# Cutting the token chains of a fused graph, mixer, attention and expert kernel into four groups

**Trace summary.** How to read it: one execution, slowest core, us unless ns; L and a number is a source line. 1 busy time by engine, 2 the same in 40 slices (tenths; PEclk the granted TensorE clock), 3 DMA queues, 4 the chain that set the end, 5 groups by cost and what they waited for, 6 DMA issues and landing times.

```text
span 923.9 us, 18107 instructions
## 1 busy us (share of the span) xinstructions
PE 860.0 (93%) x6596; PEld 788.3 (85%) x6596; DVE 672.1 (73%) x1112; ACT 576.5 (62%) x940; POOL 350.4 (38%) x184
## 2 busy tenths in 40 slices
PE   5999999999999999999999999998999678689997
PEld 3899999999999999999999998898877355378996
DVE  4677777777777777777777777768485655667776
ACT  2566666666666666666666667787776444644332
POOL 2355555555555555555555554444344300000000
PEclk8999999999999999999999999999999779769999
DMA  4200100000000000000010000000000000000000
GB/s 146 84 8 21 21 13 7 21 21 12 9 21 21 13 7 21 21 13 7 21 21 11 9 21 19 12 14 15 7 12 1 1 1 1 1 1 1 7 6 12
DMA packets 25179, 15.72 MB, mean 17 GB/s; under 512 B 22210, under 2 KB 23860, under 8 KB 24890
## 3 DMA queue, kind: packets, MB, share of 16 engines
q1 hardware_dynamic: 25146, 15.29, 6.6%
HBM read 11.91 MB, written 3.38 MB: 17 GB/s over the span
## 4 chain that ended last, share of the span: by engine, by line
PE 78%; DVE 12%; ACT 4%; issue 3%; DMA 1%; DVEq 0%; POOL 0%; SPq 0%; ACTq 0%
PE ps L359 37%; PE ps L348 8%; PE ps L368 7%; PE ps L369 7%; PE ps L370 7%; PE ps L725 2%; PE ps L713 1%; DVE buf_r L1171 1%; DVE buf L1451 1%; DVE n_tok L1561 1%; PE ps L576 1%; PE ps L714 1%; PE ps L340 1%; DVE buf L1189 1%; PE ps L486 1%
## 5 line engine op out<-in xcount | busy, mean ns | idle before, releaser
L1052 POOL TENSOR_TENSOR buf<-buf,mean_a 128x900 f32<-128x900 f32 x170 | 331.8, 1952 | 377.5 <-ACT buf L802 370.0
L359 PE MATMUL ps<-gcn_sb,buf 113*128 113x150 f32 x2736 | 391.0, 295 | 7.6 <-DVE buf_r L1171 6.8
L359 PEld LDWEIGHTS ps<-gcn_sb,buf 113*128 113x128 f32 x2736 | 361.0, 190 | 9.6 <-DVE buf_r L1171 7.9
L1171 DVE TENSOR_TENSOR buf_r<-ps,buf_r 128x450 fp32r<-128x450 f32 x342 | 212.9, 626 | 94.6 <-ACT buf_r L786 94.4
L802 ACT ACTIVATE buf<-ps,c,bn_t 128x900 f32<-128x900 f32 x171 | 188.4, 1102 | 108.5 <-PE ps L370 108.2
L786 ACT ACTIVATE buf_r<-ps 128x450 fp32r<-128x450 f32 x342 | 187.0, 548 | 94.9 <-PE ps L359 94.7
L1189 DVE TENSOR_REDUCE buf<-buf 128x900 f32 (+1 forms) x171 | 184.7, 1080 | 2.5 <-POOL buf L1052 2.2
L1176 DVE TENSOR_SCALAR buf<-ps 113x512 f32<-113x512 f32 x140 | 96.6, 690 | 74.5 <-PE ps L348 74.5
L368 PE MATMUL ps<-buf_r,w1g_h 128*128 128x450 f32 x342 | 143.5, 420 | 1.3 <-ACT buf L802 1.3
L369 PE MATMUL ps<-buf_r,w1g_h 128*128 128x450 f32 x342 | 125.6, 367 | 0.0
L370 PE MATMUL ps<-buf_r,w1g_l 128*128 128x450 f32 x342 | 124.9, 365 | 0.0
(11 more groups left out here) (188 smaller groups left out, 628.1 us busy)
## 6 DMA issues: line engine op xcount, KB each, us to landing
gx_rows<-gx_parts SPq DMA_DIRECT2D x22, 126.6 KB, 3.7
buf_g<-gx_rows SPq DMA_DIRECT2D x43, 63.3 KB
moe_sb<-moe SPq DMA_DIRECT2D x1, 2064.0 KB, 10.6
x_tile<-x SPq DMA_DIRECT2D x22, 84.4 KB, 3.5
buf_g<-gx_rows SPq DMA_DIRECT2D x43, 42.2 KB
tail_sb<-tail SPq DMA_DIRECT2D x1, 1269.5 KB, 6.2
buf_g<-gx_rows SPq DMA_DIRECT2D x43, 21.1 KB
gcn_sb<-gcn SPq DMA_DIRECT2D x1, 586.0 KB, 4.2
```

The lines of the kernel that those rows point to most:

```text
L359: mm = pe.matmul(g_ps[:, v, at:at + 2 * V], h1[:, par, b, :], g("mix", BR)[:, b % 2 * 2 * V:(b % 2 + 1) * 2 * V], start=(k == 0), stop=(k ...
L1052: pool.tensor_tensor(split(h2w[:, s % 2, :], SF), split(h2[:, s % 2, :], SF), mean_a[:].rearrange("p (a v) -> p a v", a=1).to_broadcast([P ...
L1171: dve.tensor_tensor(gl[:, par, cols], g_ps[:, v, :], gh[:, par, cols].bitcast(F32), ALU.subtract).then_inc(g_ready, 1)
```

**Old kernel.**

| what | value |
|---|---|
| median of 3 runs | 925.31 us (925.3 to 926.57) |
| the profiled execution, its time | 925.78 us |
| its span | 923.9 us |
| TensorE busy | 860.0 us (93%) |
| VectorE, ScalarE, GpSimd busy | 672.1, 576.5, 350.4 us |
| mean granted TensorE clock | 0.964 |
| chain that ended last, by engine | TensorE 78%, VectorE 12%, ScalarE 4%, issue 3% |

**Task.**

```python
def layer(x, A, W, b, g, be, m, v, relu):          # three of these, 3 -> 128 -> 128 -> 64
    x = einsum('btvc,co->btvo', x, W)
    x = einsum('uv,btvo->btuo', A, x) + b
    x = (x - m) * (g * rsqrt(v + 1e-5)) + be
    return relu(x) if relu else x
h = layer(layer(layer(x))).mean(axis=2)            # [32, 64, 64]: 32 sequences of 64 tokens

# mixer: layernorm, in_proj, conv of 3 taps, silu, cumsum along a sequence, gate, out_proj; then an MLP
h = h + attn_block(layernorm(h))
# causal attention (4 heads, 2 of keys and values), then experts
x = layernorm(h); x = x + attention(rmsnorm(x)) @ wo.T
flat = rmsnorm(x); probs = softmax(flat @ router_w.T)   # top 2 of 8, gates made to sum to one
for e in range(8):                                      # every token goes through every expert
    out += weights[:, e:e+1] * ((silu(flat @ w1[e].T) * (flat @ w3[e].T)) @ w2[e].T)
h = h + x + out
```

**Patch.** The tokens go in four groups of 4 tiles instead of two halves of 8. A group's whole chain, from the last graph layer to the router's gates, is cut into units numbered 0 to 59. Groups 0, 1 and 2 begin at steps 5, 60 and 115 of the written-out frame steps, one unit per step; what is left of group 2 and all of group 3 are placed between expert blocks. Buffers exist twice (two lanes), each group uses one PSUM bank, and its matmuls are as wide as 256 tokens where they were 512. Now 40 steps run in the loop and 131 are written out. In the written-out steps VectorE instead of ScalarE does the second half of layer 0's ReLU. TensorE's waits in layer 0 and the mix are now one per bank. The dummy matmuls are gone; the expert blocks are all written out; the expert sums move from VectorE to GpSimd, and outputs are stored per chunk.

```diff
-LOOP = NSTEP // STEPS - 4
+LOOP = 5
-WARM = (16, 16, 20)
+NG = TILES // GT
+BASES = (5, 60, 115)
+LAST_UNIT = 59
+LANES = 2
+def units_beside(s):
+    return [(g, s - base) for g, base in enumerate(BASES) if 0 <= s - base <= LAST_UNIT]
+def units_in_tail(k):
+    first = REST - BASES[2]
+    out = [(2, first + k)] if 0 <= k <= LAST_UNIT - first else []
+    return out + [(3, u) for u in range(LAST_UNIT + 1) if 3 + u * 9 // 8 == k]
...
# TensorE, a frame step
-                    if not steps or s + 1 < steps:
-                        pe.wait_ge(h1_ready[0], at + s + 2)
-                        pe.wait_ge(h1_ready[1], at + s + 2)
...
-                        layer0(s + 2)
-                    pe.wait_ge(g_ready, 2 * (at + s + 1))
+                        layer0(s + 2, at + s + 2)
...
-                        mix((s + 1) % 2)
+                        mix((s + 1) % 2, 2 * (at + s))
...
                     if steps:
-                        beside(s)
+                        for g, u in units_beside(s):
+                            unit(g, u)
...
# TensorE, after the frames
+            for j in range(MOE_BLOCKS + LAG):
+                if j < MOE_BLOCKS:
+                    up(j)
+                while done < MOE_BLOCKS and done + down_lag(done) <= j:
+                    down(done)
+                    for grp, u in units_in_tail(done):
+                        unit(grp, u)
+                    done += 1
...
# ScalarE, a frame step
-                        if steps and s + 2 >= 4:
-                            h1_relu_rest(at + s + 2, s % 2)
...
-                    if steps and s:
-                        beside(s - 1)
+                    if steps:
+                        beside(s)
                     h2_relu(at + s, s % 2)
...
# VectorE, a frame step
-                    if not steps:
+                    if not steps or s + 4 < steps:
                         h1_relu(at + s + 4, s % 2)
...
# VectorE, after the frames
+            for j in range(MOE_BLOCKS + LAG):
+                if j < MOE_BLOCKS:
+                    hidden(j)
+                c, left = divmod(j - LAG, NHB)
+                if left == NHB - 1 and c >= 0:
+                    weigh(c, 0)
+                if left == 0 and 0 < c:
+                    weigh(c - 1, 1)
+                for k, u in units_in_tail(j - LAG):
+                    unit(k, u)
+            weigh(CHUNKS - 1, 1)
...
# GpSimd, after the frames
+            def expert_sum(c):
+                two = slice(CHUNK * c, CHUNK * (c + 1))
+                pool.wait_ge(eo_gated, CHUNK * (c + 1))
+                pool.wait_ge(resid_ready, c * CHUNK // GT + 1)
+                n = NE * C // 2
+                while n >= C:
+                    link(pool.tensor_tensor(eo[:, :, 0:n], eo[:, :, 0:n], eo[:, :, n:2 * n], ALU.add))
+                    n //= 2
+                pool.tensor_tensor(y_tok[:, two, :], eo[:, :, 0:C], h_tok[:, two, :], ALU.add).then_inc(out_ready, 1)
```

More of the change, by code:

```diff
@@ L256, in program @@
[L256 to L263, removed]
@@ L351, in layer0, with mix @@
                         mm.then_inc(h1_summed, 1)
-            def mix(par):
+            def mix(par, free=None):
                 for b in range(BLOCKS):
                     v, k = divmod(b, BLOCKS // 2)
+                    if free is not None and k == 0:
+                        pe.wait_ge(g_ready, free + v + 1)
                     at = k // 2 * TRIO + k % 2 * V
@@ L402, in tile @@
                             pe.wait_ge(rows_loaded[half], LOADS * (i + j + 1))
-                        layer0(s + 2)
-                    pe.wait_ge(g_ready, 2 * (at + s + 1))
+                        layer0(s + 2, at + s + 2)
                     if not steps or s + 1 < steps:
-                        mix((s + 1) % 2)
+                        if steps and s + 2 == steps:
+                            for half in range(2):
+                                pe.wait_ge(h1_ready[half], at + s + 2)
+                        mix((s + 1) % 2, 2 * (at + s))
+                    else:
+                        pe.wait_ge(g_ready, 2 * (at + s + 1))
                     pe.wait_ge(h2_ready, at + s + 1)
@@ L445, in mixer_xc @@
[L445 to L457, removed]
@@ L493, in queries, with queries_keys @@
-            def queries(d, par, bank):
+                mm.then_inc(fc2_summed[g % LANES], 1)
+            def queries_keys(g, par):
                 if par == 0:
-                    pe.wait_ge(norm_ch, 3 * (d + 1))
+                    pe.wait_ge(norm_ch[g % LANES], 3 * (g // LANES) + 3)
+                else:
+                    pe.wait_ge(qk_ready[g % LANES], 2 * (g // LANES) + 1)
                 rows = slice(par * C, (par + 1) * C)
-                pe.matmul(ps[:, bank, :], w("wq", par * C, par * C + C), n_ch[rows, half(d)],
-                          start=True, stop=True).then_inc(q_summed, 1)
@@ new lines, in queries_keys, with fold_keys, make_values @@
+                mm.then_inc(qk_summed[g % LANES], 1)
+            def fold_keys(g):
+                pe.wait_ge(qk_ready[g % LANES], 2 * (g // LANES) + 2)
+                for par in range(2):
+                    mm = pe.matmul(ps[:, bank_of(g), par * GC:(par + 1) * GC], w("fold"), qk[:, g % LANES, par, 1, :],
+                                   start=True, stop=True)
+                mm.then_inc(kf_summed[g % LANES], 1)
+            def make_values(g):
+                pe.wait_ge(kb_ready[g % LANES], 2 * (g // LANES + 1))
+                for p in range(GP):
@@ L570, in _ @@
-            with pe.Fori(0, LOOP) as i:
-                tile(i, 0)
-            tile(LOOP, REST)
-            def stay_warm(bank, n):
-                for _ in range(n):
-                    pe.matmul(ps[:, bank, :], w1g_h[:], w1_h[:, 0:512], start=True, stop=True)
-            pe.wait_ge(h2w_free, 2 + (TILES - 1) * P // SF)
-            last_layer(1, 0, range(HT - 1))
-            fold_keys(1, 3)
-            make_values(0)
-            pe.wait_ge(h2w_free, 2 + NSTEP)
-            last_layer(1, 0, range(HT - 1, HT))
@@ new lines, in unit @@
+            def unit(g, u):
+                if u == 0:
+                    last_layer(g)
+                if u == 5:
+                    turn_norm(0, g)
+                if u == 6:
+                    mixer_in(g)
+                if u == 9:
+                    turn_xc(g)
+                if u == 10:
+                    running_sums(g)
+                if u == 12:
+                    mixer_out(g)
+                if u == 17:
+                    turn_norm(1, g)
+                if u == 18:
+                    fc1(g, 0)
+                if u == 20:
+                    fc1(g, 1)
+                if u == 21:
+                    fc2(g)
+                if u == 26:
+                    turn_norm(2, g)
+                if u == 27:
+                    queries_keys(g, 0)
+                if u == 29:
+                    queries_keys(g, 1)
+                if u == 31:
+                    fold_keys(g)
+                if u == 34:
+                    make_values(g)
+                if u == 35:
+                    scores(g, 0)
+                if u == 37:
+                    scores(g, 1)
+                if u == 39:
+                    turn_probs(g, 0)
+                if u == 41:
+                    turn_probs(g, 1)
+                if u == 42:
+                    values(g)
+                if u == 44:
+                    turn_y(g)
+                if u == 45:
+                    project_y(g)
+                if u == 50:
+                    turn_tokens(g)
+                if u == 53:
+                    router(g)
@@ L706, in up @@
+            def up(k):
+                c, b = divmod(k, NHB)
                 rows = block_of_hidden(b)[0]
+                if c % 2 == 0 and b == 0:
+                    g = c * CHUNK // GT
+                    pe.wait_ge(f_ready[g % LANES], g // LANES + 1)
                 for bank, hi, lo, done, free in ((0, w1_h, w1_l, e1_summed, silu_ready),
                                                  (2, w3_h, w3_l, e3_summed, hh_ready)):
-                    if free is not None and step >= 2:
+                    if k >= 2:
@@ L710, in up @@
                         pe.wait_ge(free, k - 1)
-                    o = ps[0:rows, bank + step % 2, 0:CT]
+                    o = ps[0:rows, bank + k % 2, 0:CT]
                     part = slice(b * P, b * P + rows)
-                    pe.matmul(o, hi[:, part], f_r[:, cols], start=True, stop=False)
-                    pe.matmul(o, lo[:, part], f_r[:, cols], start=False, stop=True).then_inc(done, 1)
-            def down(k, step, i):
-                c, b = divmod(step, NHB)
+                    tokens = f_r[:, c * CT:(c + 1) * CT]
@@ L718, in down @@
+                    pe.matmul(o, hi[:, part], tokens, start=True, stop=False)
+                    pe.matmul(o, lo[:, part], tokens, start=False, stop=True).then_inc(done, 1)
+            def down(k):
+                c, b = divmod(k, NHB)
```

(256 more changed lines are left out.)

1137 lines of the change are left out of this document (392 added, 745 removed).

**Forecast.** TensorE was taken to bound the kernel in the loop. 925 - 114 (gap) + 30 (chain beside frames) + 30 (attention, output projection, router) + 15 (stalls) gave about 886 us, between 864 and 912.

**Effect.** Run time went up by 2.5%.

The changed kernel takes 949.43 us in the median (947.14 to 950.65, 4 runs) against 925.3 us before (924.84 to 926.57): a ratio of 1.0254, 95% interval 1.0242 to 1.0266. It is 24 us slower. The profiled execution has a span of 948.8 us.

The account below looks back on a forecast made before the run.

Parts of the forecast that it names:

- The 114 us gap between the last mix and the first expert product: Between frames and experts, 710 to 824 us: second half's chain and all attention; the change removes these 114 us as a stage.
- about 30 us beside frames: Second half's chain on TensorE's queue beside frame steps: should cost as much as the first half's, so 30 us come back.
- 30 us for attention and router: Attention, output projection and router of all 16 tiles: another 30 us, estimated from their short pieces.
- 15 us of stalls: Added for TensorE idle 3 of 40 us beside chain pieces (600 to 640 us) and for VectorE's shared queue in the tail.
- The way to the slower side: VectorE stretches the 126 steps with units to 4.7 us, waits between expert blocks lower the clock: about 940 us; slower 0.11.
- VectorE works 79% of the loop: VectorE's share of the loop before the change, given beside ScalarE's 69%, with TensorE busy throughout and bounding the kernel.

**Why the prediction was wrong.**

The prediction was 886 us; the kernel took 949.4. The main cause is that the chain's units, cut small and put between dense work, met two waits that the prediction did not price: for ScalarE's table loads between the expert blocks, and for VectorE, held up by GpSimd beside the frames. With ScalarE's functions between the expert blocks made all one function, so that no table is loaded there, the kernel took 924.9 us, 24.5 us less. With GpSimd's product beside the frames cut from 900 to 75 elements it took 920.5 us, 28.9 us less. With both it took 896.7 us, 29 us under the kernel before. Either one is as large as the whole loss of 24 us; together they turn it into a gain. Neither was new: the kernel before had 15 table loads behind its frames where the changed one has 32, and VectorE pieces held up for 8.2 us in all instead of 24.0. What the same two edits would take off the kernel before was not measured, so the two gains are what these waits cost in the changed kernel, and not only what the change added.

- *The 114 us gap between the last mix and the first expert product goes.* Right: the first expert product now starts at 761.8 us, 0.2 us behind the start of the last product of layer 1 (715.7 and 817.7 us before). But the 114 us were read too long: 824 us is the first expert product on the chain of waits, while the first to run came at 817.7, 108 us behind the start of the last mix.
- *The chain's work comes back as about 30 us beside frames and 30 us for attention and router.* Not measured term by term. With the two causes above taken away and the second half of layer 0's ReLU given back to ScalarE the kernel took 888.6 us, 3 us from the forecast. That agrees with the sum of these terms and the 15 us of stalls, but not with where they were put: the frames then ended only 9 us later than before, and the rest took 162.9 us (208.2 before), so most of what came back lies behind the frames.
- *"To that I add 15 us of stalls."* This is the step that failed. It was read from a stretch beside the old chain, where TensorE was idle 3 of 40 us. That stretch had ScalarE doing the second ReLU, half the tokens' chain without attention, and no Silu of the experts beside the units. It did show VectorE held up by GpSimd (a piece that takes 0.17 us elsewhere took 1.82), but only as often as there. The runs showed 61 us more in its place: 24.5 for table loads and 28.9 for VectorE held up by GpSimd (52.8 with both edits together), and 8.1 more for the ReLU on VectorE. With the 15 that makes some 76, if the other terms stand.
- *Table loads were not in the sum at all.* Before, 21 loads of 1.283 us; after, 52. The experts use Silu in every block, and each square root, Gelu and exponential between two blocks loads its table and Silu's again. Before, the chain of the second half and the attention ran ahead of the blocks, and the blocks had 3 reloads. The 18 loads beside the frames cost next to nothing: without these too the kernel took 923.7 us, 1.2 less and within the spread of the runs, and the frames ended no earlier.
- *The way to the slower side: VectorE, with the second ReLU and chain pieces, stretches the steps, and waits between blocks pull the clock down; 940 us.* The mechanism was there, at a chance of 0.11. The steps with units average 4.41 us, not 4.7; the ReLU alone is 15.0 us (934.4 with it back on ScalarE and nothing else changed); the granted clock between the blocks was 0.83 to 0.87. But its larger part was not VectorE's own work: it was VectorE standing still. 19 of its pieces, 0.15 to 0.7 us long elsewhere, lasted up to 2.5 us, until a GpSimd instruction was over (for 17 of them its product of 1.95 us) or a little beyond; they were 24.0 us too long in all, and with the short product 0.15 us were left.
- *VectorE works 79% of the loop.* The forecast gave this share and took no wait for VectorE from it beyond the stalls. The share hid that VectorE's evictions, which empty the memory that TensorE writes to, come at fixed places of a step: a delay of 1.7 us there made TensorE wait 1.24 and 1.10 us and then run its mix in 3.86 us instead of 2.32.

What stays open: the stage behind the frames still takes 162.3 us without table loads, where eight chunks at 10.8 us are 86; how much of the rest is the chain's own matmuls, now 256 tokens wide instead of 512, and how much is engines waiting for each other between units was not tried.

**What to carry to other kernels.**

Before small units of one stage are put between pieces of another, list the functions that ScalarE will alternate between: each alternation is two table loads (2 x 1.283 us here), hidden where ScalarE has slack before a slower engine, and about three fifths on the path here where its result is awaited in every block. Look also at which VectorE pieces will run beside GpSimd's: a piece of 0.2 us can last as long as GpSimd's instruction (1.94 us here). Such a wait is booked as busy time, so it shows only against the shortest piece of the same line and shape; here the trace before had six to find. A price for stalls read in one stage holds only for the mix of functions and engines that this stage had.

**What the runs showed of the hardware that was not expected.**

VectorE waits for GpSimd by the kind of its instruction. Between 184 and 762 us of the trace after, 268 VectorE pieces that read PSUM or are reductions began while GpSimd was at work, and none was longer for it. Of 28 pieces that work element by element on SBUF alone, 19 were, until GpSimd ended or a little beyond. (A twentieth, of 1.85 us, has no like in its kernel to compare it with; with GpSimd's short product it took 0.25.) It goes the other way too: eight of GpSimd's products lasted 2.04 to 2.56 us instead of 1.95, each beside a VectorE product or sum of two operands in SBUF. The Trainium skill (SBUF — State Buffer, Who interferes with whom) says that the two engines share a pair of ports as an exclusive lock, which a VectorE instruction with two SBUF inputs or in a two-port mode needs and a reduction does not. The trace agrees: the piece that began 0.06 us behind a GpSimd product took 1.94 us instead of 0.19.

A table load delays ScalarE by little more than its own 1.283 us: Silu ended at 774.01 us, the load ran from 774.03, and Gelu began at 775.33. The Trainium skill (ScalarE: Activation LUTs, What ACT_TABLE_LOAD costs) gives the same 1283 ns and adds a drain of about 1380 ns for every switch. This trace shows no such second part: 1.32 us lie between the two functions, and the measurement decides.

A wait of one or two us in a full stretch can cost more than itself. After waits of 1.24 and 1.10 us TensorE was granted 0.50 of its clock from 462 to 465 us, and the mix took 3.86 us instead of 2.32. It need not: with the ReLU back on ScalarE, TensorE still waited 16 times for VectorE's mix eviction beside the frames, up to 3.1 us, yet the granted clock from 184 us to the end of the frames was 1.00 and no product of layer 1 took over 373 ns, where the longest had taken 579 against a median of 367.
